# Hand-written orders for the first and last five steps of a 32-group graph kernel, and filler transposes on TensorE in them

### What does this kernel compute?

```python
h = relu(layernorm(x)); x = x + L0(h, adj)   # norm(adj + I) @ (h W) + b
h = relu(layernorm(x)); x = x + L1(h, adj)   # two 1-d convolutions (1 and 17 taps), message passing, a GRU cell
h = relu(layernorm(x)); x = x + L2(h, adj)   # softmax(h h^T) * adj, three masked products, layernorm with ln_w, ln_b
h = relu(layernorm(x)); x = x + L3(h, adj)   # gate * (adj-product of h theta) + (1 - gate) * (h W_h), elu
```

### Which lines change?

`schedule` takes a head, a loop body and a tail. The loop body is the old `one_step` for steps 5 to 30 on every engine. Head (steps 0 to 4) and tail (steps 31 to 35) are written out call by call, in an order of their own. The tail lists 5 steps but is one sequence without step borders, as is the head.

The other edits: GpSimd does group 0's degree power, both its scale factors, `adji` and `xb` ahead of the constants of the columns; the splitting of the weights is cut into single calls that stand apart; for the last group VectorE does the masks, the diagonal product, the two rows of the L2 layernorm and the scaled input of the L3 product (`masks_v`, `hsd_v`, `ln_v`, `hn_v`), which GpSimd and ScalarE did; and TensorE transposes the identity into a bank that nobody uses at that time (`warm`), 72 times in the head and 94 times in the tail.

```diff
+            def warm(spare, count):
+                for _ in range(count):
+                    nc.tensor.transpose(PS[:, spare, 0:N], ident, ident)
...
             pe.wait_ge(eye_in, 16)
+            warm(2, 16)
             pe.wait_ge(weights_in, 48)
+            def head():
+                u0(nth(0))
+                y0(nth(0))
+                warm(2, 30)
+                h1T(nth(0))
+                warm(2, 10)
+                conv1(nth(0))
+                msg(nth(0))
+                warm(2, 12)
+                sT(nth(0))
+                warm(2, 4)
+                cv0(nth(0))
+                dist(nth(0))
+                cvM(nth(0))
+                u0(nth(1))
+                nmp(nth(0))
+                y0(nth(1))
...
+            def tail():
...
+                hlB(nth(30))
+                gruH(nth(31))
+                gruN(nth(31))
+                h3T(nth(29))
+                ctx_(nth(30))
+                gruX(nth(31))
+                g3(nth(29))
+                hg(nth(29))
+                gruT(nth(31))
+                fhom(nth(29))
+                warm(0, 24)
+                h2T(nth(31))
+                warm(0, 8)
+                hlA(nth(31))
+                hlB(nth(31))
+                warm(0, 12)
+                h3T(nth(30))
+                ctx_(nth(31))
+                g3(nth(30))
+                warm(0, 4)
+                fhom(nth(30))
+                hg(nth(30))
+                warm(0, 40)
+                h3T(nth(31))
+                warm(0, 6)
+                g3(nth(31))
+                hg(nth(31))
+                fhom(nth(31))
```

GpSimd, first calls of the head, and group 0's first scale factors:

```diff
             def pw0(g):
...
+                pool.wait_ge(v_deg, g.n + 1)
+                if g.first:
+                    pp.tensor_tensor(DN[:, s, 4:12], PW[:, p, 4:12], MHALF[:, 4:12], ALU.pow)
                 pool.wait_ge(v_bn[0], g.n + 1)
                 pp.tensor_tensor(PW[:, p, 0:4], MV[0][:, p, :, 1], EPS[:, 0:4], ALU.add).then_inc(p_ve[0], 1)
-                pool.wait_ge(v_deg, g.n + 1)
                 pool.wait_ge(p_ve[0], g.n + 1)
-                pp.tensor_tensor(DN[:, s], PW[:, p], MHALF[:], ALU.pow).then_inc(p_pw[0], 1)
+                own = slice(0, 4 if g.first else 12)
+                pp.tensor_tensor(DN[:, s, own], PW[:, p, own], MHALF[:, own], ALU.pow).then_inc(p_pw[0], 1)
...
+            def head():
+                pw0(nth(0))
+                adji(nth(0))
+                xb(nth(0))
+                columns()
+                rs1(nth(0))
+                cd(nth(0))
```

VectorE, the work that it takes over for the last group, and the first calls of its head (before, `bn1` of group 0 was followed by all four low parts and both tap sums):

```diff
+            def masks_v(g):
+                dve.wait_ge(v_de, g.n + 1)
+                vv.tensor_tensor(DL[:], DE[:], mask(1), ALU.mult)
+                vv.tensor_tensor(DR[:], DE[:], mask(2), ALU.mult).then_inc(v_masks, 1)
+
+            def hsd_v(g):
+                dve.wait_ge(v_diag, g.n + 1)
+                vv.tensor_tensor(HSD[:], HLR[:, :, 1, 0:D], per_graph(DG[:, g.slot % 2]), ALU.mult).then_inc(v_hsd, 1)
+
+            def ln_v(g):
+                dve.wait_ge(a_ch, g.n + 1)
+                vv.tensor_tensor(CH[:], CH[:], row("L2_gnn_ln_w"), ALU.mult).then_inc(v_ln, 1)
+                dve.wait_ge(v_ln, 1)
+                vv.tensor_tensor(CH[:], CH[:], row("L2_gnn_ln_b"), ALU.add).then_inc(v_ln, 1)
+
+            def hn_v(g):
+                dve.wait_ge(a_xh3, g.n + 1)
+                vv.tensor_tensor(HN[:], XH3[:], per_graph(DN[:, g.slot, 8:12]), ALU.mult).then_inc(v_hn, 1)
...
+            def head():
+                deg(nth(0))
+                bn0(nth(0))
+                low_part(0)
+                tap_sum(0)
+                x1(nth(0))
+                bn1(nth(0))
+                deg(nth(1))
+                bn0(nth(1))
+                low_part(1)
+                low_part(2)
+                h1L(nth(0))
+                tap_sum(1)
+                low_part(3)
```

More of the change, by code:

```diff
@@ L81, in first, with last @@
         return isinstance(self.n, int) and self.n == 0
+    @property
+    def last(self):
+        return self.n == GROUPS - 1
 def group(turn, step, lag):
@@ L311, in build, with nth, schedule @@
         out_d = out.rearrange("(s g) n d -> s n g d", g=G)
[L313 to L320, removed]
+        def nth(n):
+            return Group(n, n % ROUND, n // ROUND)
+        def schedule(head, one_step, tail):
+            head()
+            for t in range(HEAD, TAIL):
+                one_step(t)
+            tail()
         block = ctx.enter_context(nc.Block())
@@ L453, in rs2, with copy_lsr @@
             def rs2(g):
[L454 to L459, removed]
-                rstd(2, g).then_inc(p_rs[2], 1)
+                rstd(2, g).then_inc(p_rs[2], 1)
+            def copy_lsr():
+                pool.wait_ge(split_lo, stages_of("wlsr"))
+                for half in (0, 1):
+                    for t, part in zip((H2WH, H2WL), w("wlsr", 0, 3)):
+                        last = pp.tensor_copy(t[:, half, D:4 * D], part)
+                last.then_inc(lsr_copied, 1)
             def rs3(g):
@@ new lines, in one_step @@
+            def one_step(t):
+                a, b, c, d, e = (nth(t - lag) for lag in range(LAGS))
+                xb(b)
+                dl(e)
+                di(e)
+                hsd(e)
+                cd(c)
+                rs4(e)
+                pw0(b)
+                lnw(e)
+                adji(b)
+                rs2(d)
+                lnb(e)
+                rs3(e)
+                rs1(b)
+            def tail():
+                di(nth(27))
+                xb(nth(30))
+                dl(nth(27))
+                hsd(nth(27))
+                cd(nth(29))
+                rs4(nth(27))
+                pw0(nth(30))
+                lnw(nth(27))
+                adji(nth(30))
+                rs2(nth(28))
+                lnb(nth(27))
+                rs3(nth(27))
+                rs1(nth(30))
+                xb(nth(31))
+                di(nth(28))
+                dl(nth(28))
+                hsd(nth(28))
+                cd(nth(30))
+                rs4(nth(28))
+                pw0(nth(31))
+                lnw(nth(28))
+                adji(nth(31))
+                rs2(nth(29))
+                lnb(nth(28))
+                rs3(nth(28))
+                rs1(nth(31))
+                di(nth(29))
+                dl(nth(29))
+                hsd(nth(29))
+                cd(nth(31))
+                rs4(nth(29))
+                lnw(nth(29))
+                lnb(nth(29))
+                rs2(nth(30))
+                rs3(nth(29))
+                dl(nth(30))
+                di(nth(30))
+                hsd(nth(30))
+                rs4(nth(30))
+                rs2(nth(31))
+                lnw(nth(30))
+                lnb(nth(30))
+                rs3(nth(30))
+                di(nth(31))
+                rs4(nth(31))
+                rs3(nth(31))
@@ L564, in _ @@
+            schedule(head, one_step, tail)
         @block.scalar
@@ L737, in ex @@
                 aa(bank("ex"), FH[:], ACT.Exp).then_inc(a_ex, 1)
[L739 to L791, removed]
@@ L793, in _ @@
-            schedule(one_step)
+            def head():
+                hp(nth(0))
+                high_part(0)
+                u0e(nth(0))
+                high_part(1)
+                high_part(2)
+                high_part(3)
+                xh1(nth(0))
+                h1H(nth(0))
+                h1Te(nth(0))
+                c1(nth(0))
+                sum_high(0)
+                c1H(nth(0))
+                sum_high(1)
+                msgr(nth(0))
+                sTe(nth(0))
+                exp(nth(0))
+                hp(nth(1))
+                mE(nth(0))
+                u0e(nth(1))
+                nmH(nth(0))
+                xh1(nth(1))
+                q2(nth(0))
+                xcH(nth(0))
+                h1H(nth(1))
+                h1Te(nth(1))
+                c1(nth(1))
+                c1H(nth(1))
+                r(nth(0))
+                msgr(nth(1))
+                sTe(nth(1))
+                nn(nth(0))
+                z(nth(0))
+                hp(nth(2))
+                u0e(nth(2))
+                exp(nth(1))
+                xh2(nth(0))
+                mE(nth(1))
+                h2H(nth(0))
+                hp(nth(3))
+                simA(nth(0))
+                nmH(nth(1))
+                simB(nth(0))
+                xh1(nth(2))
+                h1Te(nth(2))
+                h1H(nth(2))
+                xcH(nth(1))
+                c1(nth(2))
+                q2(nth(1))
+                c1H(nth(2))
+                z(nth(1))
+                r(nth(1))
+                nn(nth(1))
+                ch(nth(0))
+                sTe(nth(2))
+                exp(nth(2))
+                u0e(nth(3))
+                msgr(nth(2))
+                xh2(nth(1))
+                mE(nth(2))
+                nmH(nth(2))
+                h2H(nth(1))
+                xh3(nth(0))
+                simA(nth(1))
+                hn3(nth(0))
+                simB(nth(1))
+                xh1(nth(3))
```

(342 more changed lines are left out.)

446 lines of the change are left out of this document (265 added, 181 removed).

### What does the profiler show before the change?

One profiled execution on the slowest core, in us unless ns is written; L12 is line 12 of the kernel. 1 busy time (PEld: TensorE's weight loads), 2 busy tenths in 40 slices (PEclk: granted clock), 3 DMA queues, 4 the chain that ended last, 5 costly groups with the idle time before them and its releaser, 6 DMA issues.

```text
span 1109.4 us, 21161 instructions
## 1 busy us (share of the span) xinstructions
PE 1005.9 (91%) x6880; PEld 916.4 (83%) x6880; DVE 940.5 (85%) x3144; ACT 787.2 (71%) x1959; POOL 676.0 (61%) x1026
## 2 busy tenths in 40 slices
PE   1678999999999999999999999999999999999852
PEld 1567988899888888998888888988888899888742
DVE  2367899999999999999999999999999999998753
ACT  2346777877777777777777777777777777777542
POOL 6445666666666666666666666666666666665441
PEclk9989999999999999999999999999999999999966
DMA  6100101111111011111110111111101111100000
GB/s 194 29 20 1 30 1 40 39 39 39 40 39 39 3 38 40 39 40 39 40 39 4 36 40 39 39 39 39 39 8 32 39 39 39 39 21 11 10 10 19
DMA packets 69276, 37.93 MB, mean 34 GB/s; under 512 B 2352, under 2 KB 68528, under 8 KB 69168
## 3 DMA queue, kind: packets, MB, share of 16 engines
q1 hardware_dynamic: 69168, 36.59, 11.4%
HBM read 28.19 MB, written 8.39 MB: 33 GB/s over the span
## 4 chain that ended last, share of the span: by engine, by line
PE 47%; DVE 34%; POOL 7%; ACT 6%; issue 5%; DVEq 0%; POOLq 0%; ACTq 0%
PE banks L1123 11%; PE banks L1125 10%; PE banks L1124 10%; DVE ST L827 5%; PE banks L1135 4%; DVE X L861 3%; PE banks L1129 3%; PE banks L1331 3%; PE banks L1332 3%; POOL CH L534 2%; POOL RS L446 2%; DVE OUT L1054 2%; DVE MV L833 2%; DVE banks L1049 2%; DVE NML L924 2%
## 5 line engine op out<-in xcount | busy, mean ns | idle before, releaser
L1123 PE MATMUL banks<-SH,WHI 128*128 128x256 f32 x576 | 176.5, 306 | 9.0 <-DVE SL L877 9.0
L1125 PE MATMUL banks<-SH,WLO 128*128 128x256 f32 x576 | 165.6, 287 | 0.0
L1124 PE MATMUL banks<-SL,WHI 128*128 128x256 f32 x576 | 165.3, 287 | 0.0
L444 POOL TENSOR_TENSOR VE<-MV,EPS 128x4 f32<-128x4 f32 x96 | 24.8, 259 | 159.1 <-DVE NM L835 159.1
L583 ACT ACTIVATE XH<-X,NR,RS 128x128 f32<-128x128 f32 x256 | 105.3, 483 | 20.7 <-POOL NR L448 20.7
L1123 PEld LDWEIGHTS banks<-SH,WHI 128*128 128x128 f32 x576 | 110.5, 192 | 9.5 <-issue 9.5
L1124 PEld LDWEIGHTS banks<-SL,WHI 128*128 128x128 f32 x576 | 110.8, 192 | 0.0
L1125 PEld LDWEIGHTS banks<-SH,WLO 128*128 128x128 f32 x576 | 110.0, 191 | 0.0
L446 POOL TENSOR_TENSOR RS<-VE,MHALF 128x4 f32<-128x4 f32 x96 | 97.5, 1016 | 7.5
L1129 PE MATMUL banks<-EYE,XH 128*128 128x128 f32 x384 | 59.3, 278 | 29.2 <-ACT XH L583 29.2
L827 DVE BATCH_NORM_STATS2 ST<-X 128x6 f32<-128x128 f32 x384 | 83.4, 279 | 2.2
(11 more groups left out here) (188 smaller groups left out, 3727.0 us busy)
## 6 DMA issues: line engine op xcount, KB each, us to landing
X<-in_x SPq DMA_DIRECT2D x32, 256.0 KB, 4.2
ADJ<-in_adj SPq DMA_DIRECT2D x32, 256.0 KB, 4.5
ADJT<-in_adjT SPq DMA_DIRECT2D x32, 256.0 KB, 3.1
out<-OUT SPq DMA_DIRECT2D x32, 256.0 KB, 3.3
X<-in_split_w SPq DMA_DIRECT2D x1, 512.0 KB, 6.3
WSTAGE<-in_split_w SPq DMA_DIRECT2D x1, 512.0 KB, 7.1
X3M<-in_split_w SPq DMA_DIRECT2D x1, 512.0 KB, 7.9
OUT<-in_split_w SPq DMA_DIRECT2D x1, 512.0 KB, 8.7
```

The costliest lines, as they stand in the source:

```text
L1123: mm(o, wh, hi, start=start, stop=False)
L1124: mm(o, wh, lo, start=False, stop=False)
L1125: return mm(o, wl, hi, start=False, stop=stop)
```

### How fast was the old version?

| what | before |
|---|---|
| median of three runs | 1110.13 us |
| profiled execution, its span | 1111.21 us, 1109.4 us |
| TensorE busy | 1005.9 us, 91% |
| VectorE, ScalarE, GpSimd busy | 940.5, 787.2, 676.0 us |
| TensorE busy in 140 to 180 us | 39.23 of 40 us |
| TensorE busy in 0 to 100 us, from its stretches | 59.5 of 100 us |
| TensorE busy in 1000 to 1040 us | 38.2 of 40 us |
| TensorE busy in 1040 to 1109.4 us | 34.7 of 69.4 us |

### What happened to the run time?

Run time went down by 2.7%.

The changed kernel took 1079.18 us (median of 4 runs, 1078.05 to 1080.57) against 1110.38 us for the kernel before (4 runs). The ratio is 0.9726, with a 95% interval of 0.9704 to 0.9748: 31 us less.

What follows compares the result with a forecast made beforehand. TensorE was taken to bound the middle and latency the first 100 us and last 69 us. Head 19 us and tail 13 us off 1110 us gave 1078 us; allowing for new waits, 1079 us was forecast, range 1067 to 1092 us.

Steps and rivals of the forecast that it cites:

- That TensorE bounds the middle: Middle of the run: TensorE full (39.23 of 40 us), loop order unchanged, so those steps should cost what they did.
- Two waits of group 0's chain: Run's start: HP at about 10 us, 5 us earlier; small GpSimd add down from 5.74 to some 0.3 us, another 5 us.
- The free order of groups 1 to 3: First steps of the run: the freer order fills gaps, guessed at 5 us.
- The clock in the head: Warm transposes bring first products from half to full clock, about 2 us, and part of the 60 to 80 us loss, 2 us.
- The tail, 13 us: Last 69 us, nearly all group 31's chain: higher clock, work moved to VectorE, product exchange and freer order save 13 us.
- the clock with 5 us: Group 31's chain at the end: products at about half clock gain some 5 us from the clock.
- the move of the last group's work to VectorE with 3 us: Group 31's chain: masks, layernorm rows and HN on VectorE should give about 3 us.
- the exchange of TensorE's last two products with 2 us: End of the run: putting hg before fhom gives 2 us.
- the order with 3 us: End of the run: the freer order of groups 29 to 31 gives about 3 us.
- The strongest way to the other side: Fixed call orders misfit real latencies, transposes hold up h1T or h3T: about 1116 us; slower by over 0.3%, chance 0.03.

### Why was the prediction right, and which of its terms were off?

The change gave hand-written orders to the first and last five steps of a software pipeline over 32 groups of graphs, and filled TensorE's waits there with transposes that nobody reads (fillers). It took the kernel from 1110.38 to 1079.18 us. The main cause of these 31 us is a shorter head: two waits on group 0's own chain are gone, and in the new orders of the first steps TensorE waits less and runs at the higher clock. Group 0's final operation started 24.9 us earlier (127.90 us in place of 152.80 us), and the full middle of the run carried that on, at 31.6 us a group in both kernels. Of the 24.9 us, 9.5 us came with the edits of group 0's start alone, which made the kernel before 11.4 us faster (1098.95 us). Another 11.6 us came with the new orders for groups 1 to 3; up to 2 us of these may belong to the start edits, since the trace that parts the two is of an execution 2.2 us over its median. The tail, from group 26's final operation to group 31's, gave 8.2 us.

**That TensorE bounds the middle, and the change acts at the ends, where latency bounds: right.** 26 groups took 822.7 us before and 823.0 us after.

**Two waits of group 0's chain would go, 5 us each: right.** The first activation of ScalarE came at 10.22 us in place of 15.09 us, since GpSimd does the degree power ahead of its constants. A GpSimd add of four values for each partition took 0.20 us in place of 5.74 us, since VectorE no longer splits the weights at that time. Both edits together, without the rest, brought 9.5 us at group 0's final operation, near the 10 us that were forecast. With VectorE's weight split put back in one piece the add took 3.98 us and the kernel 3.9 us more. The Trainium skill, SBUF — State Buffer, section "SBUF: two separate sides", says that VectorE and GpSimd share one pair of ports that one of them holds alone for a whole instruction, VectorE also with an operation of two SBUF inputs. The traces agree that the add waits while such splits run; they differ on how long, as the last section shows.

**The free order of groups 1 to 3, guessed at 5 us: the mis-sized term of the head.** It is worth 9.4 to 11.6 us. The guess had no row behind it. Without fillers in either kernel, TensorE's waits in 40 to 140 us were 8.7 us in the old order and 2.5 us in the new one, and two stretches at a clock of 0.83 and 0.92 (60 to 80 and 80 to 100 us) became 1.00. So an idle TensorE cost twice here, by the wait and by the lower clock of what came next. The gain does not come from one place alone: with the longest of these waits shortened from 5.7 to 2.0 us by one exchange on VectorE, group 0's final operation came 2.8 us earlier, and with VectorE's whole new order beside the old ones of the other engines it came 2.4 us later. VectorE's new order pays only together with that of at least one other engine; with which of them was not run.

**The clock in the head, 4 us from fillers: too high, and half of it put down to the wrong edit.** The forecast was 2 us at the first products and 2 us in 60 to 80 us, where the clock was 0.75. In that second stretch the new orders without any filler had a clock of 1.00, and fillers alone in the old order 0.83: the orders raised it. All in all, without fillers group 0's final operation came 3.75 us later in one trace, but two other kernels with the very same head and its fillers had it only 0.8 us earlier than that. In the kernel before, fillers alone gave 2.1 us in all.

**The tail, 13 us: too much; 8.2 us were measured.** Its terms were the clock with 5 us, the move of the last group's work to VectorE with 3 us, the exchange of TensorE's last two products with 2 us and the order with 3 us. Taken out of the changed kernel one at a time, the fillers cost 4.2 us of the tail, the move 4.1 us and the whole order with that exchange 3.4 us, where it was given 5 us. What failed is the addition: these costs make 11.7 us, and all three edits together gave 8.2 us. With fillers, move or order missing, the other two gave 4.0, 4.1 and 4.8 us, and the fillers alone 1.9 us, so that the cost of taking one out counts gains that it has only beside the others. Nor did the fillers raise the clock over the whole end of the chain: the row of 40 ended 4.5 us before the last transposes, and of the last two eightfold products the first took 1.86 us in place of 2.06 us, the second 0.91 us in place of 2.07 us.

**The strongest way to the other side, a fixed order that makes an engine stand before a late result: it did not happen to the whole, and it does happen to a part.** VectorE's new order alone made the kernel 4.3 us slower than the start edits without it.

Head and tail missed by 6 us up and 5 us down, so that the sum, 32 us, met 31 us partly by luck: two errors cancelled.

### What carries over to other kernels?

In this software pipeline, whose middle is full, microseconds won in the first steps were kept to the end: 24.9 us at group 0 and 24.6 us at group 26. Read them off one operation that all groups have, and treat the filling and draining steps as programs of their own, on all engines together, since a new order of one engine alone can cost time. Keep VectorE's operations on two SBUF tensors away from the moments when GpSimd does a small link of the critical chain. Fillers on TensorE were worth 2.1 us in the old order and 6.9 us in the new one. Whether a row of them that reaches up to the product that counts would give more was not run.

### What was not expected of the hardware?

**The same head came out in two ways, about 3 us apart.** In the changed kernel's trace the activation behind group 0's first convolution started at 25.8 us. In the kernels with the old tail order and without the move to VectorE, whose heads have the same instructions, it started at 28.8 and 28.9 us. The changed kernel, TensorE and GpSimd:

```profile
13.78 2.08 PE L1575 MATMUL banks<-W,UT 128*128 128x128 f32 x8 [0.69 <-ACT UT L684]
...
20.21 0.20 POOL L461 TENSOR_TENSOR NR<-NM,RS 128x4 f32<-128x4 f32 x1
```

The one with the old tail order, TensorE, VectorE and GpSimd:

```profile
13.79 1.16 PE L1575 MATMUL banks<-W,UT 128*128 128x128 f32 x8 [0.69 <-ACT UT L684]
...
19.84 1.22 DVE L1046 TENSOR_TENSOR WLO<-WSTAGE,WHI 128x1024 fp32r<-128x1024 f32 x1
20.04 2.21 POOL L461 TENSOR_TENSOR NR<-NM,RS 128x4 f32<-128x4 f32 x1
```

Here an early product had full clock (1.16 us, where it was 2.08 us in the changed kernel's trace), so VectorE got to the weight split at 19.84 us and not at 20.73 us. GpSimd did not come forward with it: it was busy with its column constants up to 18.64 us, and started the add only 0.16 us earlier than in the changed kernel's trace. So the split now began 0.2 us before GpSimd's last small operation of the chain, which then took 2.21 us in place of 0.20 us. In the kernel without the move it was the same: product 1.16 us, split at 19.98 us, that operation 1.85 us. The activation behind it started 1.85 us later with the old tail order (22.29 for 20.44 us), and TensorE, idle in between, did the next transposes near half clock (1.11 for 0.66 us): a faster product made the chain slower. That the collision was lost and won by chance of the clock is what these traces suggest; no run isolated it. Since both outcomes may occur in any of these kernels with fillers, differences of 1 to 3 us in the head between single traces of them are not read as effects of an edit. In the four kernels with the new start and without fillers that activation started at 27.7 to 28.2 us, between the two. Of the 5.8 us by which the trace with the old tail order is longer than the changed kernel's, 2.4 us are such a difference and 3.4 us are the tail.

The Trainium skill, TensorE: Matmul & The Clock Gate, section "What's actually happening", says that the number of slow matmuls at a kernel's start varies from run to run of one kernel. The traces agree: one and the same product of group 0 took 2.08 us and 1.16 us.

**A small GpSimd operation is held up over several VectorE instructions, not one.** In the kernel before, the add took 5.74 us while VectorE did six operations of at most 1.22 us each back to back. The add (5.73 us in this view), and the first and last of the six:

```profile
24.32 1.22 DVE L805 TENSOR_TENSOR WLO<-X,WHI 128x1024 fp32r<-128x1024 f32 x1
24.48 5.73 POOL L444 TENSOR_TENSOR VE<-MV,EPS 128x4 f32<-128x4 f32 x1 [8.21 <-DVE NM L835]
...
29.46 0.68 DVE L814 TENSOR_TENSOR DR<-OUT 128x512 f32<-128x512 f32 x1
```

If VectorE's hold ended with each instruction, the add could have run when the first of the six ended, at 25.5 us. It ended at 30.2 us, with the last of them; the measurement decides. With the split put back in one piece it took 3.98 us beside four such operations.
